# Expert rows weighted on ScalarE and added to the output in memory by the scatter

**Trace summary.** How to read it: one execution, slowest core, us unless ns; L and a number is a source line. 1 busy time by engine, 2 the same in 40 slices (tenths; PEclk the granted TensorE clock), 3 DMA queues, 4 the chain that set the end, 5 groups by cost and what they waited for, 6 DMA issues and landing times.

```text
span 1407.1 us, 16085 instructions
## 1 busy us (share of the span) xinstructions
PE 1169.6 (83%) x4905; PEld 699.2 (50%) x4905; DVE 912.2 (65%) x2013; ACT 479.4 (34%) x916; POOL 486.4 (35%) x446
## 2 busy tenths in 40 slices
PE   3899999937677769999998999999889827788883
PEld 1444444414376445555555555555555525456562
DVE  5788888888797877777775777777465634122213
ACT  3544445355344742222223222222232212232232
POOL 4778888964362331000000000000035562323442
PEclk9999999978999979999999999999999958889997
DMA  4311112100000140000560000000001125332305
GB/s 139 112 58 58 58 58 73 44 0 1 1 0 1 60 149 16 23 22 15 220 234 1 15 23 22 15 15 16 8 29 48 43 72 136 88 84 65 89 25 190
DMA packets 60255, 81.87 MB, mean 58 GB/s; under 512 B 8684, under 2 KB 34686, under 8 KB 59681
## 3 DMA queue, kind: packets, MB, share of 16 engines
q1 hardware_dynamic: 55265, 72.54, 16.3%
q0 software_dynamic: 4672, 8.55, 1.9%
q10 hardware_dynamic: 256, 0.03, 0.0%
HBM read 33.77 MB, written 31.99 MB: 47 GB/s over the span
## 4 chain that ended last, share of the span: by engine, by line
PE 42%; issue 9%; DVE 4%; POOL 3%; ACT 2%; DMA 1%; another core or an unknown queue 1%; SPq 0%; POOLq 0%; DVEq 0%; ACTq 0%
PE banks L1683 39%; POOL expert_in_scratch L1104 2%; PE banks L1718 2%; DMA arena<-expert_out_scratch 1%; PE banks L1738 1%; POOL arena L1113 1%; ACT arena L1443 0%; PE banks L1896 0%; DVE arena L2390 0%; DMA arena<-expert_in_scratch 0%; ACT arena L1379 0%; DVE arena L2449 0%; DVE arena L2261 0%; SPq L922 0%
## 5 line engine op out<-in xcount | busy, mean ns | idle before, releaser
L1683 PE MATMUL banks<-arena 128*128 128x128 f32 (+4 forms) x1480 | 399.5, 406 | 39.8 <-issue 19.4
L1683 PEld LDWEIGHTS banks<-arena 128*128 128x128 f32 (+1 forms) x1480 | 207.8, 194 | 125.8 <-issue 86.6
L1556 PE MATMUL banks<-arena,ident 128*128 128x512 f32 x368 | 173.6, 604 | 10.8 <-DVE arena L2030 9.7
L1100 POOL IOTA arena<- 128x32 f32 x1 | 0.2, 215 | 468.3 <-DVE ttt_val_w L2272 468.3
L1132 POOL DMA_INDIRECT expert_out_scratch<-arena x80 | 79.0, 988 | 145.8 <-DVE arena L2467 124.0
L1019 POOL TENSOR_TENSOR arena<-arena 128x512 f32<-128x512 f32 x96 | 112.2, 1194 | 15.2 <-ACT arena L1173 15.2
L1556 PEld LDWEIGHTS banks<-arena,ident 128*128 128x128 f32 x368 | 67.2, 192 | 87.6 <-issue 64.3
L1366 ACT ACTIVATE arena<-banks 128x512 f32<-128x512 f32 x64 | 38.2, 597 | 175.1 <-PE banks L1718 175.1
L2030 DVE TENSOR_TENSOR arena<-arena,banks 128x512 f32<-128x512 f32 x152 | 96.1, 674 | 0.5 <-PE banks L1556 0.5
L1443 ACT ACTIVATE arena<-banks,b_s 128x410 f32<-128x410 f32 (+1 forms) x84 | 49.4, 602 | 105.0 <-PE banks L1683 85.3
L1683 PEld LDWEIGHTS banks<-ttt_proj_w,arena 128*128 128x128 f32 x512 | 67.7, 194 | 31.3 <-issue 28.7
(11 more groups left out here) (348 smaller groups left out, 2117.2 us busy)
## 6 DMA issues: line engine op xcount, KB each, us to landing
arena<-arena SPq DMA_DIRECT2D x64, 224.0 KB
arena<-expert_in_scratch SPq DMA_DIRECT2D x14, 580.5 KB
expert_in_scratch<-arena SPq DMA_DIRECT2D x4, 1225.5 KB
expert_in_scratch<-arena SPq DMA_DIRECT2D x5, 967.5 KB
arena<-kT_scratch SPq DMA_DIRECT2D x16, 256.0 KB, 2.6
arena<-k_scratch SPq DMA_DIRECT2D x16, 256.0 KB, 2.6
arena<-in_L_ffn_W_dram SPq DMA_DIRECT2D x16, 256.0 KB
arena<-expert_out_scratch SPq DMA_DIRECT2D x8, 512.0 KB, 7.1
```

The costliest lines, as they stand in the source:

```text
L1556: m = nc.tensor.matmul(bank[ACC[b % 2]][:], ident[:], src, start=first, stop=last)
L1683: return nc.tensor.matmul(out_, lhsT, rhs, start=start, stop=stop)
```

**Old kernel.**

| | before |
|---|---|
| median of 3 runs | 1406.97 us |
| profiled execution | 1409.15 us, span 1407.1 us |
| TensorE matmul busy | 1169.6 us (83%) |
| VectorE busy | 912.2 us (65%) |
| ScalarE busy | 479.4 us (34%) |
| GpSimd busy | 486.4 us (35%) |
| mean granted TensorE clock | 0.935 |
| scatters of expert outputs (L1132) | 80, 988 ns each |
| DMA | 81.87 MB, mean 58 GB/s |

**Reference program.**

```python
x = x + _L0_attn_ref(_layernorm(x), ...)
x = x + _L0_ffn_ref(_layernorm(x), ...)
x = x + _L1_attn_ref(_layernorm(x), ...)
x = x + _L1_ffn_ref(_layernorm(x), ...)

def _L1_ffn_ref(x, Wg, bg, W1, b1, W2, b2):
    ...
    probs = jax.nn.softmax(xt @ Wg + bg, axis=-1)
    gate_vals, exp_idx = jax.lax.top_k(probs, K)                       # K = 2
    gate_vals = gate_vals / jnp.sum(gate_vals, axis=-1, keepdims=True)
    ...
    buf = buf.at[eidx, pos_c].add(jnp.where(keep[:, None], xk, 0.0))   # rows by expert
    h = jax.nn.gelu(jnp.einsum('ecd,edf->ecf', buf, W1) + b1[:, None, :], approximate=True)
    ye = jnp.einsum('ecf,efd->ecd', h, W2) + b2[:, None, :]
    ...
    gathered = ye[eidx, pos_c] * (gv * keep.astype(gv.dtype))[:, None]
    out = jnp.sum(gathered.reshape(K, T, Dx), axis=0)
    return out.reshape(Bx, Sx, Dx)
```

**Modification.** ScalarE multiplies each finished expert row by its gate, and the scatter adds it in memory to the output (`compute_op=ALU.add`), where X already lies: X is stored in the forward stage, in four quarters. `y_dram`, its zero fill, the loads, the weighting and the additions at the end are gone. The gates are computed by group in the forward stage (a power of e on GpSimd, three small operations on VectorE) and travel as columns 130 and 131 of the scattered rows. Before it scatters an expert's rows GpSimd waits until all earlier scatters have landed.

```diff
-        RW = D + 1
+        RW = D + 3
...
             for q in range(NQ - 1):
+                store_x(q)
...
             load_w(0, 0)
             load_w(1, 1)
+            store_x(NQ - 1)
             sp.wait_ge(scattered.sem, scattered.at(NA))
...
             for s in range(2):
                 sp.wait_ge(yo_put[s].sem, yo_put[s].at(YO_FIRST + CT * NE // 2))
-            for q in range(NQ):
-                ...
-                    sp.dma_start(Y[:, k]..., y_v[k][:, sl, :]).then_inc(y_in[q].sem, y_in[q].unit)
-            for q in range(NQ):
-                sp.wait_ge(out_lot.sem, out_lot.at(q + 1))
-                sp.dma_start(o_v[:, sl, :], XB[:, sl, :]).then_inc(stored.sem, stored.unit)
             sp.wait_ge(stored.sem, stored.at(NQ))
```

GpSimd, forward stage and expert stage:

```diff
+                if g >= 2:
+                    pool.wait_ge(rt["apart"].sem, rt["apart"].at(g - 1))
+                if g >= 3:
+                    pool.wait_ge(rt["gated"].sem, rt["gated"].at(3 * (g - 2)))
+                pool.tensor_tensor(out=powers[:, 2, lo:hi], in0=powers[:, 0, lo:hi], in1=powers[:, 1, lo:hi], op=ALU.pow).then_inc(...)
...
                 if g >= 2:
+                    pool.wait_ge(rt["gated"].sem, rt["gated"].at(3 * (g - 1)))
                     pool.wait_ge(rt["put"].sem, rt["put"].at(g - 1))
...
+            def issued(i, s, b):
+                return YO_FIRST + CT * i + sum(min(4 * y + 4, CT) - 4 * y for y in range(3 * s) if y % 2 == b)
+            pool.wait_ge(stored.sem, stored.at(NQ))
             with pool.Fori(0, NE // 2) as i:
                 for s in range(2):
+                    for b in range(2):
+                        pool.wait_ge(yo_put[b].sem, yo_put[b].at(issued(i, s, b)))
                     for q in range(3):
-                        pool.wait_ge(ex["y"].sem, ex["y"].at(6 * i + 3 * s + q + 1))
+                        pool.wait_ge(y_scaled.sem, y_scaled.at(6 * i + 3 * s + q + 1))
                         b = (q + s) % 2
                         for j in range(4 * q, min(4 * q + 4, CT)):
                             r = P if j < CT - 1 else CL
                             pool.indirect_dma_start(
-                                out=y_dram, ..., bounds_check=TOPK * T - 1, oob_is_err=False)...
+                                out=out_rows_dram, ..., bounds_check=T - 1, oob_is_err=False, compute_op=ALU.add)...
```

ScalarE:

```diff
+            def scaled_rows(e, s, q):
+                b = (q + s) % 2
+                act.wait_ge(ex["y"].sem, ex["y"].at(3 * e + q + 1))
+                for j in range(4 * q, min(4 * q + 4, CT)):
+                    r = P if j < CT - 1 else CL
+                    ins = nc.scalar.activation(yo[0:r, b, j % 4, :], yo[0:r, b, j % 4, :], ACT.Copy, scale=y_gate[0:r, s, j:j + 1])
+                ins.then_inc(y_scaled.sem, y_scaled.unit)
 ...
             def expert(e, s):
                 ... the Gelus of expert e ...
+                for q in range(3):
+                    scaled_rows(e, s, q)
 ...
             for z, (q, c) in enumerate(LAST_ORDER):
                 ... a Gelu of the last expert ...
+                if z == FCH + FCH // 2:
+                    scaled_rows(NE - 1, 1, 0)
+            for q in (1, 2):
+                scaled_rows(NE - 1, 1, q)
-            for q in range(NQ):
-                act.wait_ge(y_in[q].sem, y_in[q].at(TOPK))
-                ... nc.scalar.activation(Y[:, k, n, :], Y[:, k, n, :], ACT.Copy, scale=gate_k[:, k, n:n + 1]) ...
```

VectorE:

```diff
+            def gates_of(g):
+                tiles, gt = slice(g * TPB, (g + 1) * TPB), rt["gated"]
+                ratio, first, apart = powers[:, 2, TPB:], XR[:, tiles, D + 1], XR[:, tiles, D + 2]
+                dve.wait_ge(rt["inv"].sem, rt["inv"].at(g + 2))
+                v.tensor_scalar(gg, ratio, 1.0, None, ALU.add)...
+                v.reciprocal(first, gg)...
+                v.scalar_tensor_tensor(apart, ratio, -1.0, first, ALU.add, ALU.mult)...
...
             def expert(e, i, s, last=False):
+                TT(y_part[:, s, full], bn_l[:, s, full, D + 2], second_at[:, bass.ds(e * CT, CT - 1)], ALU.mult)
+                ...
+                TT(y_gate[:, s, full], y_part[:, s, full], bn_l[:, s, full, D + 1], ALU.add)
...
-            weighted(0)
-            for q in range(1, NQ):
-                weighted(q)
-                summed(q - 1)
-            summed(NQ - 1)
```

More of the change, by code:

```diff
@@ L409, in build @@
         ROWS = TOPK * REGION
-        RW = D + 1
+        RW = D + 3
         FR, ZR = 19, 15
-        fill = view(25600, FR, RW)
-        zeros = view(25600 + FR * RW, ZR * RW)
+        fill = view(25500, FR, RW)
+        zeros = view(25500 + FR * RW, ZR * RW)
+        assert o7 <= 25500
         XR = view(17000, NT, RW)
@@ L430, in build @@
         ROW = view(o9, 12, NT)
+        gg = view(o9, TPB)
+        o9 += TPB
         g_stats = view(o9 + 12 * NT, TPB, 6)
@@ L435, in build @@
         second_at = sb("second_at", P, NE * CT)
-        second_id = sb("second_id", P, NE, CT)
         minus_half = sb("minus_half", P, TPB)
-        gate_k = sb("gate_k", P, TOPK, NT)
+        powers = sb("powers", P, 3, 2 * TPB)
         put_at = sb("put_at", P, NA, dt=U32)
         buf_dram = nc.dram_tensor("expert_in_scratch", (ROWS, RW), F32, kind="Internal").ap()
-        y_dram = nc.dram_tensor("expert_out_scratch", (TOPK * T, D), F32, kind="Internal").ap()
+        out_rows_dram = out.rearrange("b t d -> (b t) d")
         rt = {"xT_mm": xT5_mm.again(NB), "xT": xT5_ready.again(NB),
-              "mm": fc.again(NB), "logits": res_ready.again(NB), "shifted": logits_shifted,
-              "exp": e_exp.again(NB * NG + NT), "step": fp4_step.again(9 + 4 * 2 * NB), "prefix_mm": wqT_mm.again(2),
+              "mm": fc.again(NB), "logits": res_ready.again(NB), "apart": logits_shifted,
+              "gated": e_exp.again(NB * NG + NT), "step": fp4_step.again(9 + 4 * 2 * NB), "prefix_mm": wqT_mm.again(2),
               "choice": level_step.again(3 * 2 * NB), "place": nrm_step.again(7 * NB), "scale": unit_ready.again(NB),
@@ L448, in build @@
               "xn": ln["out"].again(3 * NT), "put": q_scaled, "counted": q_ready}
-        N_FILLED = 6 + REGION // (P * FR) + 1 + 5
+        N_FILLED = 6 + REGION // (P * FR) + 1
         fill_made = signal("fill_made")
@@ L463, in build @@
         o10 += 2 * CT
-        y_id = view(o10, 2, CT)
-        o10 += 2 * CT
+        y_part, y_gate = view(o10, 2, CT), view(o10 + 2 * CT, 2, CT)
+        o10 += 4 * CT
         bT = view(o10, CT * P)
@@ L865, in _ @@
                     sp.dma_start(buf_dram[ROWS - rest:, :], fill[0:rest, 0, :]).then_inc(filled.sem, filled.unit)
[L866 to L869, removed]
                     assert rest <= P and n_filled + 1 == N_FILLED
@@ L877, in _, with store_x @@
             by_pairs(sp, NB, load_q)
+            o_v = out.rearrange("b (p c) d -> p b (c d)", c=TPB)
+            def store_x(q):
+                sp.wait_ge(x3_ready.sem, x3_ready.at((q + 1) * NB // NQ))
+                sl = slice(q * NB // NQ, (q + 1) * NB // NQ)
+                sp.dma_start(o_v[:, sl, :], XB[:, sl, :]).then_inc(stored.sem, stored.unit)
+            for q in range(NQ - 1):
+                store_x(q)
             sp.wait_ge(f_hr.sem, f_hr.at(NB * HC))
@@ L917, in _ @@
                 sp.wait_ge(yo_put[s].sem, yo_put[s].at(YO_FIRST + CT * NE // 2))
-            y_v = y_dram.rearrange("(k b p c) d -> k p b (c d)", p=P, k=TOPK, c=TPB)
-            for q in range(NQ):
[L920 to L924, removed]
-            for q in range(NQ):
-                sp.wait_ge(out_lot.sem, out_lot.at(q + 1))
-                sl = slice(q * NB // NQ, (q + 1) * NB // NQ)
-                sp.dma_start(o_v[:, sl, :], XB[:, sl, :]).then_inc(stored.sem, stored.unit)
             sp.wait_ge(stored.sem, stored.at(NQ))
@@ L975, in _ @@
             pad(1)
+            pool.memset(powers[:, 0, TPB:], 2.718281828459045)
+            pool.memset(powers[:, 1, 0:TPB], -0.5)
             pool.memset(minus_half[:], -0.5).then_inc(rt_made.sem, rt_made.unit)
@@ L1093, in _ @@
             pool.memset(fill[:, :, 0:D], 0.0).then_inc(fill_made.sem, fill_made.unit)
-            pool.iota(fill[:, :, D:], [[0, FR]], base=T, channel_multiplier=0, allow_small_or_imprecise_dtypes=True).then_inc(fill_made.sem, fill_made.unit)
+            pool.memset(fill[:, :, D + 1:], 0.0)
+            pool.iota(fill[:, :, D], [[0, FR]], base=T, channel_multiplier=0, allow_small_or_imprecise_dtypes=True).then_inc(fill_made.sem, fill_made.unit)
             pool.memset(zeros, 0.0).then_inc(fill_made.sem, fill_made.unit)
@@ L1110, in _ @@
             for g in range(1, NB + 2):
+                lo, hi = (0 if g <= NB else TPB), (2 * TPB if g >= 2 else TPB)
                 if g <= NB:
                     pool.wait_ge(rt["ve"].sem, rt["ve"].at(g))
-                    pool.tensor_tensor(out=gs[:, 4, :], in0=gs[:, 3, :], in1=minus_half[:], op=ALU.pow).then_inc(rt["inv"].sem, rt["inv"].unit)
+                if g >= 2:
```

(74 more changed lines are left out.)

10 lines of the change are left out of this document (removed).

**After the run.** The edit hardly moved the run time (+0.21%).

The changed kernel takes 1410.7 us (median of 42 runs, 1408.21 to 1413.87) where the kernel before took 1407.31 us in the same comparison (42 runs): ratio 1.0021, 95% interval 1.0015 to 1.0028. It is slower by 0.2%, not faster.

The account below looks back on a forecast made before the run. TensorE was taken to set the expert stage's pace, needing ScalarE's first Gelus at each boundary, with a serial tail behind the last expert. Tail, gates and boundaries: 1407 - 19 + 1 + 10 = 1399 us, range 1386 to 1415.

Parts of the forecast that it names:

- The tail saves 19 us: Behind the last expert: of 24.0 us from last issue to end, 3.0 and 1.7 us stay, 19 us saved.
- 3 us had been allowed: End of the kernel: 3 us for the last adding scatter's landing and the close.
- 1.7 us for ScalarE's weighting: Ahead of the last scatter: four tiles weighted in 1.2 us, with 0.6 us of the last lot, charged 1.7 us.
- The gates cost 1 us at the start of the expert stage: Start of expert stage: last tokens' gates must be written before their rows are scattered, some 1 us on VectorE; +1 us.
- The boundaries cost 10 us, 1.5 us each: Seven expert boundaries: weighting delays the next first Gelu 6 us, mostly hidden in TensorE's existing wait; 1.5 us each, +10 us.
- the forecast had 1253.6: One expert boundary: first Gelu moves from 1247.48 to about 1253.6, 6 us later, behind the weighting of the last rows.
- The prediction's way to a loss: Expert boundaries: delay not hidden, 4 us each, 1407 - 18 + 28 = 1417 us; slower by over 0.3% given 0.23.

**Why the prediction of a gain was wrong.**

**The main cause.** By the two profiled executions the changed kernel is 3.9 us longer. The change takes 13.6 us off the stretch behind TensorE's last expert product (31.2 to 17.6 us), and pays them back in three places: 7.5 us in the forward stage, 8.4 us at the last expert, 1.6 us at the experts before. The prediction had the same terms with 19 us saved, 1 us lost at the gates and 10 us at the boundaries, a gain of 8 us. The boundaries came out at 10.0 us. The two terms that failed are the gates, 7.5 us for 1 us, and the tail, 13.6 us for 19 us; together these 11.9 us turn the gain into the loss.

Beyond that the change throws away what its own adding scatter brings. The adding scatter alone, in the kernel before, made it 34 us faster (ratio 0.9742), because the time for one expert fell from 28.0 to 19.9 us. In the changed kernel it stayed at 28.1 us, because ScalarE weights an expert's last two tiles ahead of the next expert's first Gelu, and these tiles wait for a buffer that a scatter has to free: TensorE stood 6.39 us at the boundary between the third and the fourth expert, and then worked at half clock for some 3 us. That wait hangs on the scatter: with a writing one in the changed kernel, which holds GpSimd for 0.99 us and not 1.56 us, VectorE waited 4.86 us for the buffer instead of 7.74 us, and one expert took 25.6 us. With the order of ScalarE's work turned round at every boundary, and nothing else, the changed kernel took 1377.41 us (ratio 0.9791 against 1.0021), and one expert 22.3 us. That is about 32 us (1.0021 - 0.9791 = 0.023 of 1407 us).

**"The tail saves 19 us": right in kind, too large.** It was 13.6 us. Against the 24.0 us behind the last issue the prediction charged 4.7 us, and it was 10.4 us. The stretch behind the last issue shrank from 24.0 to 5.3 us, where 3 us had been allowed. Ahead of it the prediction charged 1.7 us for ScalarE's weighting and took the scatter at the cost of a writing one. But an adding scatter holds GpSimd for 1.56 us and not 0.99 us, so ten of them in a row need 5.7 us more; from TensorE's last product to the end of the last issue it took 5.1 us more. The 5.3 us behind the last issue are not the adding: with a writing scatter there were 6.9 us.

**"The gates cost 1 us at the start of the expert stage": the step that failed most.** The prediction counted the last group of tokens alone and put the other seven at nothing, without a reason. VectorE's small operations and GpSimd's power lie on the loop from one group to the next, so they cost in each of them: a group took 17.4 us instead of 16.2 us, and the expert stage began 7.5 us later. With the gates left out, all else being as changed, the group took 16.2 us again and VectorE's copy of the second expert's rows moved from 1187.71 to 1178.79. The row that would have told it was in the trace of the kernel before:

```profile
1069.03 0.16 DVE L2304 TENSOR_TENSOR arena<-arena 128x4 f32<-128x4 f32 x1 [0.56 <-POOL arena L1113]
```

VectorE stood 0.56 us idle for GpSimd's power in this group and as long in the next ones, so whatever lengthens the power lengthens the group.

**"The boundaries cost 10 us, 1.5 us each": the sum came out by luck.** From the first products of the stage to TensorE's last one the cost was 10.0 us, but 8.4 us of them at the last expert. At the others almost nothing was lost, yet not because the delay lay hidden in the hold-up that the kernel before has there. One wait took the place of another of about the same length: the adding scatter removes the old hold-up, and TensorE's wait for ScalarE came instead. The prediction took the old hold-up for something fixed that runs out beside the weight loads. That it isn't fixed shows in the kernel before as well, where the adding scatter removes it, and so does a writing scatter that is only paced: with a memset of about 0.5 us ahead of each, the kernel before took 1359.39 us (ratio 0.9661). At the boundary between the third and the fourth expert the first Gelu came at about 1262.3 where the forecast had 1253.6, mostly because all of it runs later in the changed kernel; counted from VectorE's addition of the expert's first lot the forecast had 12.3 us and it was 12.9 us, so the delay itself was well sized.

**The last expert.** From its rows to TensorE's last product it took 37.0 us instead of 28.6 us. Turning round ScalarE's order at that boundary alone gave nothing in all (ratio 1.0033), and this stretch was still 36.3 us: the weighting of the eighth expert's first lot then stood ahead of the last Gelus and waited in its turn for a buffer, and TensorE stood 6.21 us. What does shorten it is a faster scatter: with a writing one, and ScalarE's order as changed, it took 33.5 us, and TensorE's stand at the last boundary fell from 6.53 to 3.05 us. With both, writing scatter and order turned round, it took 32.8 us. So 3.5 us of the 8.4 us are the adding scatter's longer hold of GpSimd, on which the buffers wait. The 4.2 us that are left even with both were not taken apart.

**The other side.** The prediction's way to a loss, 4 us at each of seven boundaries and 1417 us, did not happen either: the six boundaries before the last cost 0.1 us each, and the loss is 0.2%.

**What stays open.** Why writing scatters that start every 1.28 us hold up TensorE and ScalarE in the kernel before, when starts every 1.62 us do not. The trace shows the place: TensorE busy 2.25 us of 7, at full clock, with 4.7 us of waits for nothing computed between 1240 and 1262 us and 1.2 us for ScalarE, which itself stood meanwhile. The pace was shown to matter by experiment, and the mechanism was not found. Two guesses find no support in the traces. For loading of code: between 1240 and 1262 us, around that boundary of the kernel before, no packet ran on the two instruction queues. For a high rate of transfers alone: they moved 210 GB/s from 1248 to 1250 us while TensorE was busy 1.18 us of 2, and with the paced writing scatter 287 GB/s from 1249 to 1251 us while it was busy 1.86 us of 2. The pace is not all either: with the changed kernel's widths, its waits for landing and ScalarE's order turned round, the fast writing scatter gave 24.3 us for one expert and the slower adding one 22.3 us, so the hold-up is present there too, but weaker.

**What to carry to other kernels.**

Before an engine is given work between two stages, look for what that work waits for, not for how long it takes: at one boundary 0.69 us of weighting cost TensorE 6.4 us, because it stood in order ahead of Gelus whose products were ready, and moving it behind them at every boundary was worth some 32 us, more than the 13.6 us that the change took off the end. A term found in one round of a loop has to be multiplied by the rounds unless another engine is shown to pace them. And where the trace shows a wait for nothing computed, don't treat it as a cushion for new work: try what takes it away.

**What was not expected of the hardware.**

An indirect scatter of 128 rows of 512 bytes held GpSimd for 1555 to 1575 ns when it adds in memory and for 983 to 993 ns when it writes. The packets on GpSimd's queue, those of 64 other scatters among them, rose from 4672 to 13504 in the changed kernel, and just so in the kernel before with nothing changed but the adding. GpSimd's power took 1.04 us for 4 elements a partition and 1.67 us for 8. And slower issues made the kernel faster: at a start every 1.28, 1.62 and 1.86 us the kernel before took 28.0, 19.2 and 19.9 us for one expert (the last one with adding scatters), with a granted clock of TensorE over the stage of 0.90 in the first case and 0.99 in the others.

The wait for all earlier scatters that the change adds was not tried without: the Trainium skill (page "DMA: Bandwidth & Descriptors", section "Rules for kernel authors") says that an accumulating transfer beside another access of the same bytes can lose additions, and no run here shows it.
